# A vision transformer block on one core: both layernorms of a pair of groups move between the halves of the exponentials, with two sets of buffers, and 60 zero matmuls go out

## The chip, the cores and the metric

The kernel runs on one core of a Trainium2 chip. The metric is the device time of one execution in microseconds (us), the median of several runs. TensorE is called PE in the profile, VectorE DVE, ScalarE ACT, GpSimd POOL and SyncE SP.

## The reference, cut to what matters

64 images of 3x96x96 are cut into 36 patches of 768 numbers each; with a class token that is 37 tokens of 256 numbers per image. What is computed:

```
h = concat(cls_tok, patches @ W.T + b + pos)          # 64 x 37 x 256
n = (h - mean(h)) / sqrt(var(h) + 1e-5)               # first layernorm
q, k, v = n @ W_query.T, n @ W_key.T, n @ W_value.T   # 16 heads of 16, scaled
h = h + softmax(causal(q @ k.T)) @ v @ W_proj.T       # scaled
n = (h - mean(h)) / sqrt(var(h) + 1e-5)               # second layernorm
h = h + bf16(fp8(n) @ fp8(W_ffn).T * scale + bias)    # one scale for all of n
```

The fp8 scale of the last line is taken over all tokens of all images, so the work has two passes: everything up to the second layernorm for all images, then the last line.

## The kernel before, in words

Three images make a group of 111 tokens; there are 22 groups, the last with one image. Every engine has its program written out by hand, in order, and semaphores between the engines. In the first pass (`pass_one`) each engine runs `step(i, q)` for i from -4 to 23, and step i holds work of several groups: attention of group i, tokens and layernorm of groups i + 2 and i + 3, splitting of the patches of group i + 4, the output of group i - 1 and the second layernorm of group i - 2. Even and odd steps differ (`p = q % 2`, 0 in an even step): the products for queries and keys, and the layernorms that they read, are made for two groups at a time. The layernorms of groups i + 2 and i + 3 fall in an even step, the key and query products of both in the odd step behind it.

Products in full fp32 precision are made as three products of rounded parts: `x_high` (ScalarE, `round_patches`, L615) and `x_low` (GpSimd, `low_patches`, L799) are the parts of the patches, `probs_high` (ScalarE, `exponentials`, L672) and `probs_low` (GpSimd, `low_probs`, L821) those of the softmax numerators, and so on.

The first layernorm of a group passes through four engines. TensorE's `patches` (L354) makes the tokens in `bank[2]`; VectorE's `tokens` (L908) adds the bias and position into `tok[0]`, and `token_statistics` copies them into `h` (L914) and takes mean and variance (L915, L918). GpSimd's `inverse_deviation` (L782, L784) and `layernorm_shift` (L791, L793) make the factor `rstd[0]` and `shift` with four instructions on one column. ScalarE's `layernorm` (L621) makes `ln[p]` from `tok[0]`. TensorE's `turn_layernorms` (L333) transposes the two `ln` tiles of a pair into `bank[0]`, `copy_layernorms` (ScalarE, L634) and `low_layernorms` (VectorE, L894) split them, and `keys`, `queries` and `values` read them. There is one `tok[0]`, one `stats[0]`, one `shift`: `tokens` waits until the layernorm of the group before has read them (`wait(dve, ln_ready, g)`), and so does `layernorm_shift`. The second layernorm uses `tok[1]`, `stats[1]`, `rstd[1]`.

In an even step ScalarE runs one layernorm, the four exponentials of `exponentials(i)` (two for each half of the heads, b = 0 and 1), and the other layernorm. TensorE's `plain_scores(i + 1)` makes the scores of the next group in two halves; between them it runs `turn_layernorms`, ahead of which stand six zero matmuls (`keep_busy(bank[0], AWAIT_SHIFT)`, L504, products of a tile of zeros that nobody reads). The second half waits for the exponentials of the half b = 1, since they read the same PSUM. VectorE then takes `rest_of_values` (`v_rest`, L943, behind the rounding of the values on ScalarE, L652), the two `maxima` (L950) with `low_layernorms` between them, and in the odd step `sum_parts` (L990), the reciprocal, `high_max` (L882), `divide` (L1003) and `low_max` (L887). `low_max` releases `shifted_scores` of that step on TensorE (L454, L461), and `divide` releases `turn_attention` (L432).

```
# GpSimd, step(i, q), even steps: before
inverse_deviation(i + 2, 0, ...); layernorm_shift(i + 2)
low_patches(i + 4, p)
inverse_deviation(i - 2, 1, ...)
inverse_deviation(i + 3, 0, ...); layernorm_shift(i + 3)
low_probs(i)
```

SyncE loads the patches of group g into `x_sb[g % 2]` when `low_patches` of group g - 2 has read that tile.

## Time and profile before

| what | value |
|---|---|
| median of 3 runs | 342.41 us (342.03 to 342.65) |
| the profiled execution | 343.8 us, of which 342.0 us from its first to its last instruction |
| PE busy | 302.9 us (89%) |
| DVE busy | 266.1 us (78%) |
| POOL busy | 220.6 us (64%) |
| ACT busy | 163.8 us (48%) |
| mean granted clock of TensorE | 0.925 of 2.4 GHz |

The first pass ends at about 300 us; in the second pass, of about 40 us, the granted clock is at one half and TensorE is mostly idle. Busy shares are averages over both passes. A granted clock of 1.00 is 2.4 GHz and 0.50 is 1.2 GHz. In the timelines each row is one instruction or several like ones in a row: start and length in us, engine, line, operation, what it writes and reads, how many, and in brackets how long the engine was idle ahead of it and what released it.

### The profile page before, as it was taken

What the parts mean: (1) busy time and instruction counts of PE and PEld (TensorE: products, weight loads), DVE (VectorE), ACT (ScalarE), POOL (GpSimd) and SP (SyncE); (2) the same over time, 40 slices, a digit from 0 to 9 for tenths busy, and PEclk for the clock granted to TensorE, in tenths of its full rate; (3) what the DMA queues carried; (4) which work ended last, traced back from release to release, by engine and by line L of the source; (5) the groups of instructions that cost most, each with busy time, mean ns of one, the idle gap of its engine ahead of it and who ended that gap; (6) DMA issues with size and microseconds to landing.
All of it is one profiled execution on the core that took longest, in us unless ns stands there. A gap on an engine that the chain in (4) does not pass through costs nothing.

```text
span 342.0 us, 8260 instructions
## 1 busy us (share of the span) xinstructions
PE 302.9 (89%) x3120; PEld 241.8 (71%) x3120; DVE 266.1 (78%) x626; ACT 163.8 (48%) x276; POOL 220.6 (64%) x278
## 2 busy tenths in 40 slices
PE   7779996999999999999999999999999999625552
PEld 4657785988888788789789788887887876313331
DVE  3547499678798698697896887986986966689995
ACT  5327653346554653762664565546526633034420
POOL 8262858577777757957957877777477466225561
PEclk9989999699999999999999999999999999955555
DMA  7611110110110110110110101100000000001114
GB/s 250 206 51 39 43 40 4 40 41 2 43 42 0 42 43 2 41 42 3 43 42 0 49 34 42 40 2 3 3 3 0 2 2 3 0 0 51 55 53 126
DMA packets 7888, 13.05 MB, mean 38 GB/s; under 512 B 1309, under 2 KB 4138, under 8 KB 7850
## 3 DMA queue, kind: packets, MB, share of 16 engines
q1 hardware_dynamic: 7850, 12.53, 12.6%
q8 instruction: 25, 0.41, 0.5%
q14 instruction: 13, 0.11, 0.1%
HBM read 10.10 MB, written 2.42 MB: 37 GB/s over the span
## 4 chain that ended last, share of the span: by engine, by line
PE 70%; DVE 7%; POOL 7%; issue 7%; ACT 3%; DMA 2%; SPq 2%; POOLq 0%; DVEq 0%; ACTq 0%
PE bank L354 12%; PE scores L461 9%; PE bank L396 8%; PE bank L385 6%; PE scores L491 6%; PE scores L454 5%; PE bank L504 5%; PE bank L424 5%; PE bank L475 4%; PE scores L496 4%; POOL y_fp L859 4%; DMA x_sb<-x_groups 2%; PE bank L333 1%; PE bank L432 1%; POOL h L865 1%
## 5 line engine op out<-in xcount | busy, mean ns | idle before, releaser
L821 POOL TENSOR_TENSOR probs_low<-probs,probs_high 111x888 f16<-111x888 f32 (+1 forms) x44 | 80.2, 1842 | 2.7 <-ACT probs_high L672 2.7
L806 POOL TENSOR_TENSOR q_low<-q_full,q_high 128x444 fp32r<-128x444 f32 x22 | 26.3, 1199 | 29.5 <-DVE q_high L937 29.5
L950 DVE TENSOR_REDUCE row_max<-scores 111x8 f32<-111x888 f32 (+1 forms) x44 | 45.0, 1044 | 0.1
L782 POOL TENSOR_TENSOR var_eps<-mean_var,eps_col 111x1 f32<-111x1 f32 (+1 forms) x44 | 9.3, 212 | 52.4 <-DVE mean_var L918 27.2
L672 ACT ACTIVATE probs<-scores 111x888 f32<-111x888 f32 (+1 forms) x44 | 39.6, 900 | 3.0 <-PE scores L461 3.0
L672 ACT ACTIVATE probs_high<-scores 111x888 f16<-111x888 f32 (+1 forms) x44 | 39.8, 904 | 0.0
L354 PE MATMUL bank<-w_tok_high,x_high 128*111 128x256 f32 (+1 forms) x126 | 37.9, 301 | 1.4 <-DVE tok L908 1.3
L799 POOL TENSOR_TENSOR x_low<-x_sb,x_high 128x666 fp32r<-128x666 f32 (+1 forms) x22 | 35.1, 1597 | 2.0 <-ACT x_high L615 1.9
L354 PE MATMUL bank<-w_tok_low,x_high 128*111 128x256 f32 (+1 forms) x126 | 36.2, 287 | 0.0
L354 PE MATMUL bank<-w_tok_high,x_low 128*111 128x256 f32 (+1 forms) x126 | 36.1, 286 | 0.0
L504 PE MATMUL bank<-warm 128*111 128x444 bf16 x118 | 28.2, 378 | 1.3 <-POOL warm L759 1.3
L990 DVE TENSOR_REDUCE weighted<-bank 111x68 f32<-111x204 f32 (+1 forms) x88 | 27.2, 362 | 2.5 <-PE bank L385 2.4
L908 DVE TENSOR_TENSOR tok<-bank,row_add_sb 111x256 f32<-111x256 f32 (+1 forms) x22 | 9.3, 424 | 24.3 <-ACT ln L621 16.7
L659 ACT ACTIVATE attn_high<-bank 128x222 fp32r<-128x222 f32 (+1 forms) x22 | 7.8, 354 | 42.7 <-PE bank L432 42.7
L385 PE MATMUL bank<-v_parts,probs_high 111*128 111x51 bf16 (+1 forms) x352 | 24.1, 186 | 3.6 <-DVE v_rest L943 1.7
L461 PE MATMUL scores<-q_high,k_high 32*111 32x222 f32 (+1 forms) x176 | 27.3, 306 | 0.0
L784 POOL TENSOR_TENSOR rstd<-var_eps,minus_half 111x1 f32<-111x1 f32 (+1 forms) x44 | 25.0, 568 | 3.5
L385 PEld LDWEIGHTS bank<-v_parts,probs_high 111*128 111x128 f16 (+1 forms) x352 | 20.1, 96 | 8.7 <-issue 6.7
L491 PE MATMUL scores<-aux_keys_wide,aux_bf 40*111 40x444 bf16 (+1 forms) x88 | 25.2, 366 | 0.5 <-ACT probs_high L672 0.4
L615 ACT ACTIVATE x_high<-x_sb 128x666 fp32r<-128x666 f32 (+1 forms) x22 | 16.2, 738 | 19.1 <-PE bank L354 17.0
L859 POOL TENSOR_TENSOR y_fp<-y_sum,y_magic 111x512 bf16<-111x512 f32 x11 | 13.8, 1259 | 17.7 <-DVE y_sum L1156 17.7
L454 PE MATMUL scores<-aux_bf,aux_keys_wide 104*128 104x111 bf16 x352 | 25.2, 215 | 0.0
(143 smaller groups left out, 867.0 us busy)
## 6 DMA issues: line engine op xcount, KB each, us to landing
x_sb<-x_groups SPq DMA_DIRECT2D x22, 333.0 KB, 2.9
out<-h SPq DMA_DIRECT2D x10, 192.0 KB
w_tok_sb<-w_tok SPq DMA_DIRECT2D x2, 384.0 KB, 4.3
out<-h SPq DMA_DIRECT2D x10, 30.0 KB
w_q_sb<-w_q SPq DMA_DIRECT2D x1, 256.0 KB, 4.5
w_k_sb<-w_k SPq DMA_DIRECT2D x1, 256.0 KB, 8.0
w_v_sb<-w_v SPq DMA_DIRECT2D x1, 256.0 KB, 8.2
w_ffn_sb<-w_ffn SPq DMA_DIRECT2D x1, 256.0 KB, 7.2
```

Of the source, the lines that this page charges most:

```text
L354: mm = pe.matmul(bank[2][0:n, 0:DIM], xs[:, c, 0:n], ws[:, c, :], start=(c == 0 and k == 0), stop=(c == CHUNKS - 1 and k == 2))
L385: mm = pe.matmul(bank[out_bank][:, at:at + PARTS * VW], part[b][0:n, s * ROWS:s * ROWS + WIDE], v_parts[p][0:n, head, :, :], start=(part i ...
L396: mm = pe.matmul(bank[b][:, half * 2 * ROWS:(half + 1) * 2 * ROWS], ws[:, c, half * 128:(half + 1) * 128], ls[:, c, :, :], start=(half == ...
L454: pe.matmul(scores[b][:, s // 4, (s % 4) * ROWS:(s % 4 + 1) * ROWS], aux_keys_wide[:, at:at + WIDE], aux_bf[:, :], start=(s % 4 == 0), sto ...
L461: mm = pe.matmul(heads_of(b, j, half, n), ks[r:r + 32, half, p, 0:n], qs[r:r + 32, p, half, :, :], start=False, stop=(half == 1 and k == 2 ...
L491: pe.matmul(scores[b][0:n, j, 0:4 * ROWS], aux_bf[MASK_ROW:AUX, 0:n], aux_keys_bf[MASK_ROW:AUX, 0:4, :], start=True, stop=False, skip_grou ...
L504: pe.matmul(out_bank[0:ROWS, 0:4 * ROWS], warm[:, 0:ROWS], warm[:, :], start=True, stop=True)
L672: ins = act.activation(dst[:, :, 0:n].rearrange("p (j s) t -> p j s t", j=2), scores[b][0:n, :, 0:4 * ROWS].rearrange("p j (s t) -> p j s ...
L799: pool.tensor_tensor(x_low[p][:, :, 0:n], x_sb[p][:, :, 0:n], x_high[p][:, :, 0:n].bitcast(F32), ALU.subtract).then_inc(x_low_ready, 1)
L821: pool.tensor_tensor(slots_of(probs_low, b, n), probs[0:n, part, 0:n], slots_of(probs_high, b, n), ALU.subtract).then_inc(probs_low_ready, 1)
L859: pool.tensor_tensor(y_fp8[p][:, :, :].rearrange("p g d -> p (g d)"), y_sum[p][:, :], y_magic[p][:, :], ALU.subtract).then_inc(y_rounded, 1)
L950: dve.tensor_reduce(row_max[0:n, b * 8:(b + 1) * 8].rearrange("p (j s) -> p j s", j=2), scores[b][0:n, :, 0:4 * ROWS].rearrange("p j (s t) ...
```

## The change

- `tok`, `stats`, `mean_var`, `var_eps` and `rstd` have three buffers instead of two: 0 and 1 for the first layernorm of even and odd groups, `SECOND` = 2 for the second layernorm. `shift` and `minus_rstd` have two. So `tokens(g)` and `layernorm_shift(g)` wait for the layernorm of group g - 2 instead of that of g - 1.
- ScalarE: both layernorms of a pair stand between the two halves of the exponentials of the even step. Those of groups 0 and 1, where there are no exponentials, stand in step -2. `copy_layernorms` moves from the head of the odd step to the end of the even one, between `round_values` and `middle_values`.
- GpSimd: in even steps `low_patches(i + 4)` moves behind `low_probs(i)`, and the second layernorm's factor (`inverse_deviation(i - 2)`) stands between the two first ones. Odd steps keep their order.
- VectorE: in `token_statistics` the statistics stand ahead of the copy into `h`.
- TensorE: the six zero matmuls ahead of `turn_layernorms` go in all ten pairs that have them (60 of 146). All other zero matmuls stay.

The core of the diff:

```diff
-AWAIT_SHIFT = 6
...
-        tok = [sb(f"tok{k}", [ROWS, DIM]) for k in range(2)]
+        tok = [sb(f"tok{k}", [ROWS, DIM]) for k in range(3)]
...
-        shift = sb("shift", [ROWS, 1])
+        shift = [sb(f"shift{p}", [ROWS, 1]) for p in range(2)]
...
                 wait(pe, attn_low_ready, g - 2)
-                if isinstance(g, int) and g > 0:
-                    keep_busy(bank[0], AWAIT_SHIFT)
                 pe.wait_ge(ln_ready, g + 2)
...
                     ins.then_inc(exp_done, 1)
+                    if b == 0 and g % 2 == 0:
+                        pair_layernorms(g + 2)
+
+            def pair_layernorms(g):
+                for e in range(2):
+                    if g + e < GROUPS:
+                        layernorm(g + e, e)
...
-                if p == 1 and runs(i, 1):
-                    copy_layernorms(i + 1)
...
-                if p == 0 and runs(i, 2):
-                    layernorm(i + 2, 0)
                 if runs(i, 0):
                     exponentials(i)
-                if p == 0 and runs(i, 3):
-                    layernorm(i + 3, 1)
+                elif isinstance(i, int) and i == -2:
+                    pair_layernorms(0)
                 if runs(i, 1):
                     round_values(i + 1, 1 - p)
+                if p == 0 and runs(i, 2):
+                    copy_layernorms(i + 2)
+                if runs(i, 1):
                     middle_values(i + 1, 1 - p)
...
-                wait(pool, ln_ready, g)
...
+                wait(pool, ln_ready, g - 1)
...
                     inverse_deviation(i + 2, 0, aggr_done, eps_added, rstd_ready)
-                    layernorm_shift(i + 2)
-                late = isinstance(i, int) and i == -2
-                if runs(i, 4) and not late:
+                    layernorm_shift(i + 2, 0)
+                if p == 0 and runs(i, -2):
+                    inverse_deviation(i - 2, SECOND, aggr2_done, eps2_added, rstd2_ready)
+                if p == 0 and runs(i, 3):
+                    inverse_deviation(i + 3, 1, aggr_done, eps_added, rstd_ready)
+                    layernorm_shift(i + 3, 1)
+                if p == 1 and runs(i, 4):
                     low_patches(i + 4, p)
...
                     low_probs(i)
+                if p == 0 and runs(i, 4):
+                    low_patches(i + 4, p)
...
-                wait(dve, ln_ready, g)
-                dve.tensor_tensor(tok[0][0:n, :], bank[2][0:n, 0:DIM], row_add_sb[0:n, :], ALU.add).then_inc(h_added, 1)
+                wait(dve, ln_ready, g - 1)
+                dve.tensor_tensor(tok[g % 2][0:n, :], bank[2][0:n, 0:DIM], row_add_sb[0:n, :], ALU.add).then_inc(h_added, 1)
...
-                dve.tensor_copy(h[0:n, bass.ds(g, 1), :].rearrange("p g d -> p (g d)"), tok[0][0:n, :]).then_inc(h_kept, 1)
-                dve.bn_stats(stats[0][0:n, :], tok[0][0:n, :]).then_inc(stats_done, 1)
-                dve.wait_ge(row_add_ready, 1)
+                dve.bn_stats(stats[k][0:n, :], tok[k][0:n, :]).then_inc(stats_done, 1)
+                dve.tensor_copy(h[0:n, bass.ds(g, 1), :].rearrange("p g d -> p (g d)"), tok[k][0:n, :]).then_inc(h_kept, 1)
```

GpSimd, from the subtraction of the patches of an even step to that of the odd step behind it, before:

```order
L799 TENSOR_TENSOR x_low<-x_sb,x_high 128x666
L782 TENSOR_TENSOR var_eps<-mean_var,eps_col 111x1
L784 TENSOR_TENSOR rstd<-var_eps,minus_half 111x1
L782 TENSOR_TENSOR var_eps<-mean_var,eps_col 111x1
L784 TENSOR_TENSOR rstd<-var_eps,minus_half 111x1
L791 TENSOR_TENSOR minus_rstd<-rstd,minus_one 111x1
L793 TENSOR_TENSOR shift<-mean_var,minus_rstd 111x1
L821 TENSOR_TENSOR probs_low<-probs,probs_high 111x888 x2
L812 TENSOR_TENSOR v_parts<-v_rest,v_parts 111x16x16
L799 TENSOR_TENSOR x_low<-x_sb,x_high 128x666
```

The same place in the changed kernel (its lines are five higher):

```order
L787 TENSOR_TENSOR var_eps<-mean_var,eps_col 111x1
L789 TENSOR_TENSOR rstd<-var_eps,minus_half 111x1
L787 TENSOR_TENSOR var_eps<-mean_var,eps_col 111x1
L789 TENSOR_TENSOR rstd<-var_eps,minus_half 111x1
L796 TENSOR_TENSOR minus_rstd<-rstd,minus_one 111x1
L798 TENSOR_TENSOR shift<-mean_var,minus_rstd 111x1
L826 TENSOR_TENSOR probs_low<-probs,probs_high 111x888 x2
L804 TENSOR_TENSOR x_low<-x_sb,x_high 128x666
L817 TENSOR_TENSOR v_parts<-v_rest,v_parts 111x16x16
L804 TENSOR_TENSOR x_low<-x_sb,x_high 128x666
```

The first `x_low` now stands behind both `probs_low`, and only `v_parts` is between it and the second. The six small instructions ahead of `probs_low` are the two of the second layernorm and the four of the pair's second group, without a long one among them.

ScalarE, from the exponentials of an even step to the layernorm's transposed copy, before (the `ln` ahead of them belongs to the pair's first group):

```order
L621 ACTIVATE ln<-tok,shift,rstd 111x256
L672 ACTIVATE probs<-scores 111x888
L672 ACTIVATE probs_high<-scores 111x888
L672 ACTIVATE probs<-scores 111x888
L672 ACTIVATE probs_high<-scores 111x888
L621 ACTIVATE ln<-tok,shift,rstd 111x256
L652 ACTIVATE v_parts<-bank 111x16x16
L627 ACTIVATE v_parts<-v_rest 111x16x16
L634 ACTIVATE ln_high<-bank 128x444
L615 ACTIVATE x_high<-x_sb 128x666
```

The same place in the changed kernel:

```order
L671 ACTIVATE probs<-scores 111x888
L671 ACTIVATE probs_high<-scores 111x888
L620 ACTIVATE ln<-tok,shift,rstd 111x256 x2
L671 ACTIVATE probs<-scores 111x888
L671 ACTIVATE probs_high<-scores 111x888
L651 ACTIVATE v_parts<-bank 111x16x16
L633 ACTIVATE ln_high<-bank 128x444
L626 ACTIVATE v_parts<-v_rest 111x16x16
L614 ACTIVATE x_high<-x_sb 128x666
```

Both `ln` now stand between the second and third exponential, and `ln_high` stands ahead of the second `v_parts`, which waits for VectorE.

## Rows read from the trace of the kernel before

**Rows 1.** Busy time by stretch (us), one pair of steps; PEclk is the granted clock.
```profile
124.13:148.10 23.97, 23.79 (x271) 19.65 (x269) 19.75 (x51) 13.03 (x23) 17.86 (x22) 1.00 0.12 31
```

**Rows 2.** Timeline of PE, steps 8 and 9: start, us, line, op, operands.
```profile
137.01 0.27 PE L461 MATMUL scores<-q_high,k_low 32*111 32x222 f32 x2
...
141.05 1.33 PE L504 MATMUL bank<-warm 128*111 128x444 bf16 x6
142.28 0.60 PE L333 MATMUL bank<-ident_sb,ln 111*128 111x111 f32 x4
...
147.52 0.38 PE L396 MATMUL bank<-ln_low,w_q_high 128*128 128x222 f32 x2
...
148.10 0.57 PE L454 MATMUL scores<-aux_bf,aux_keys_wide 104*128 104x111 bf16 x8
```

**Rows 3.** Timeline of DVE, steps 8 and 9.
```profile
134.66 0.42 DVE L1003 TENSOR_TENSOR attn<-weighted,inv_sum 111x256 f32<-111x256 f32 x1
...
135.41 0.29 DVE L914 COPY h<-tok 111x256 f32<-111x256 f32 x1
...
142.54 0.42 DVE L943 TENSOR_TENSOR v_rest<-bank,v_parts 111x256 f32<-111x256 f32 x1 [1.11 <-ACT v_parts L652]
...
147.00 0.75 DVE L1003 TENSOR_TENSOR attn<-weighted,inv_sum 111x256 f32<-111x256 f32 x1
```

**Rows 4.** Timeline of POOL, steps 8 and 9.
```profile
136.40 0.19 POOL L782 TENSOR_TENSOR var_eps<-mean_var,eps_col 111x1 f32<-111x1 f32 x1 [1.70 <-DVE mean_var L918]
...
137.75 1.62 POOL L799 TENSOR_TENSOR x_low<-x_sb,x_high 128x666 fp32r<-128x666 f32 x1
139.31 0.26 POOL L782 TENSOR_TENSOR var_eps<-mean_var,eps_col 111x1 f32<-111x1 f32 x1
...
140.23 0.19 POOL L782 TENSOR_TENSOR var_eps<-mean_var,eps_col 111x1 f32<-111x1 f32 x1
...
141.54 3.72 POOL L821 TENSOR_TENSOR probs_low<-probs,probs_high 111x888 f16<-111x888 f32 x2
...
145.84 1.62 POOL L799 TENSOR_TENSOR x_low<-x_sb,x_high 128x666 fp32r<-128x666 f32 x1
```

**Rows 5.** Timeline of ACT, step 8.
```profile
137.84 0.60 ACT L621 ACTIVATE ln<-tok,shift,rstd 111x256 f32<-111x256 f32 x1 [1.38 <-POOL shift L793]
138.34 0.90 ACT L672 ACTIVATE probs<-scores 111x888 f32<-111x888 f32 x1
139.13 0.90 ACT L672 ACTIVATE probs_high<-scores 111x888 f16<-111x888 f32 x1
...
141.62 0.60 ACT L621 ACTIVATE ln<-tok,shift,rstd 111x256 f32<-111x256 f32 x1
```

**Rows 6.** Timeline of all engines, start of the kernel.
```profile
14.75 3.16 PE L504 MATMUL scores<-warm 128*111 128x444 bf16 x16
...
16.22 0.42 DVE L908 TENSOR_TENSOR tok<-bank,row_add_sb 111x256 f32<-111x256 f32 x1 [2.79 <-ACT ln L621]
...
17.74 0.54 POOL L782 TENSOR_TENSOR var_eps<-mean_var,eps_col 111x1 f32<-111x1 f32 x1 [2.88 <-DVE mean_var L918]
...
20.47 0.62 PE L333 MATMUL bank<-ident_sb,ln 111*128 111x111 f32 x4 [2.56 <-ACT ln L621]
...
24.41 0.76 PE L396 MATMUL bank<-ln_low,w_k_high 128*128 128x222 f32 x4
```

**Rows 7.** Busy time by stretch (us) where the granted clock changes.
```profile
10.70:14.10 3.40, 2.07 (x16) 1.88 (x17) 1.66 (x5) 1.10 (x3) 0.52 (x2) 1.00 0.85 299
17.50:20.90 3.40, 0.83 (x7) 0.43 (x6) 1.34 (x3) 0.60 (x1) 2.93 (x5) 1.00 0.03 10
20.90:24.30 3.40, 3.40 (x15) 2.75 (x14) 1.82 (x3) 1.94 (x4) 2.27 (x2) 0.50 0.34 100
55.00:58.40 3.40, 1.66 (x36) 1.47 (x35) 3.40 (x4) 0.83 (x2) 3.17 (x3) 1.00 0.00 0
58.50:65.30 6.80, 5.87 (x38) 5.29 (x34) 5.24 (x18) 0.89 (x3) 2.29 (x6) 0.50 0.00 1
```

More of the change, by code:

```diff
@@ L127, in vit_block @@
         x_low = [sb(f"x_low{p}", [128, CHUNKS, ROWS], F32R) for p in range(2)]
-        stats = [sb(f"stats{p}", [ROWS, 6]) for p in range(2)]
-        mean_var = [sb(f"mean_var{p}", [ROWS, 2]) for p in range(2)]
-        var_eps = [sb(f"var_eps{p}", [ROWS, 1]) for p in range(2)]
-        rstd = [sb(f"rstd{p}", [ROWS, 1]) for p in range(2)]
-        shift = sb("shift", [ROWS, 1])
+        stats = [sb(f"stats{p}", [ROWS, 6]) for p in range(3)]
+        mean_var = [sb(f"mean_var{p}", [ROWS, 2]) for p in range(3)]
+        var_eps = [sb(f"var_eps{p}", [ROWS, 1]) for p in range(3)]
+        rstd = [sb(f"rstd{p}", [ROWS, 1]) for p in range(3)]
+        shift = [sb(f"shift{p}", [ROWS, 1]) for p in range(2)]
         minus_one = sb("minus_one", [128, 1])
-        minus_rstd = sb("minus_rstd", [ROWS, 1])
+        minus_rstd = [sb(f"minus_rstd{p}", [ROWS, 1]) for p in range(2)]
         ln = [sb(f"ln{p}", [ROWS, DIM]) for p in range(2)]
@@ L234, in rows_of @@
             return LAST_ROWS if isinstance(g, int) and g == GROUPS - 1 else ROWS
+        SECOND = 2
         def runs(i, lead):
@@ L620, in layernorm @@
                 wait(act, t1_done, g if p == 0 else g - 1)
-                act.activation(ln[p][0:n, :], tok[0][0:n, :], ACT.Identity, bias=shift[0:n, 0:1],
-                               scale=rstd[0][0:n, 0:1]).then_inc(ln_ready, 1)
+                act.activation(ln[p][0:n, :], tok[p][0:n, :], ACT.Identity, bias=shift[p][0:n, 0:1],
+                               scale=rstd[p][0:n, 0:1]).then_inc(ln_ready, 1)
             def middle_values(g, p):
@@ L784, in inverse_deviation, with layernorm_shift @@
                 pool.tensor_tensor(rstd[q][0:n, :], var_eps[q][0:n, :], minus_half[0:n, :], ALU.pow).then_inc(ready, 1)
-            def layernorm_shift(g):
+            def layernorm_shift(g, p):
                 n = rows_of(g)
                 pool.wait_ge(rstd_ready, g + 1)
-                wait(pool, ln_ready, g)
-                pool.tensor_tensor(minus_rstd[0:n, :], rstd[0][0:n, :], minus_one[0:n, :], ALU.mult).then_inc(rstd_turned, 1)
+                wait(pool, ln_ready, g - 1)
+                pool.tensor_tensor(minus_rstd[p][0:n, :], rstd[p][0:n, :], minus_one[0:n, :], ALU.mult).then_inc(rstd_turned, 1)
                 pool.wait_ge(rstd_turned, g + 1)
-                pool.tensor_tensor(shift[0:n, :], mean_var[0][0:n, 0:1], minus_rstd[0:n, :], ALU.mult).then_inc(ln_shift_ready, 1)
+                pool.tensor_tensor(shift[p][0:n, :], mean_var[p][0:n, 0:1], minus_rstd[p][0:n, :], ALU.mult).then_inc(ln_shift_ready, 1)
             def low_patches(g, p):
@@ L829, in step @@
                     inverse_deviation(i + 2, 0, aggr_done, eps_added, rstd_ready)
-                    layernorm_shift(i + 2)
-                late = isinstance(i, int) and i == -2
-                if runs(i, 4) and not late:
-                    low_patches(i + 4, p)
-                if runs(i, -2):
-                    inverse_deviation(i - 2, 1, aggr2_done, eps2_added, rstd2_ready)
-                if p == 0 and runs(i, 3):
-                    inverse_deviation(i + 3, 0, aggr_done, eps_added, rstd_ready)
-                    layernorm_shift(i + 3)
-                if late:
-                    low_patches(i + 4, p)
+                    layernorm_shift(i + 2, 0)
[5 more added lines that the diff above has]
+                if p == 1 and runs(i, 4):
+                    low_patches(i + 4, p)
+                if p == 1 and runs(i, -2):
+                    inverse_deviation(i - 2, SECOND, aggr2_done, eps2_added, rstd2_ready)
                 if p == 1 and runs(i, 1):
@@ L959, in add_attention @@
                 hg = h[0:n, bass.ds(g, 1), :].rearrange("p g d -> p (g d)")
-                dve.tensor_tensor(tok[1][0:n, :], bank[1][0:n, 0:DIM], hg, ALU.add).then_inc(h2_added, 1)
+                dve.tensor_tensor(tok[SECOND][0:n, :], bank[1][0:n, 0:DIM], hg, ALU.add).then_inc(h2_added, 1)
             def second_statistics(g):
@@ L966, in second_statistics @@
                 dve.wait_ge(h2_added, g + 1)
-                dve.bn_stats(stats[1][0:n, :], tok[1][0:n, :]).then_inc(stats2_done, 1)
-                dve.tensor_copy(hg, tok[1][0:n, :]).then_inc(h2_kept, 1)
+                dve.bn_stats(stats[SECOND][0:n, :], tok[SECOND][0:n, :]).then_inc(stats2_done, 1)
+                dve.tensor_copy(hg, tok[SECOND][0:n, :]).then_inc(h2_kept, 1)
                 dve.wait_ge(row_add_ready, 1)
                 dve.wait_ge(stats2_done, g + 1)
-                dve.bn_aggr(mean_var[1][0:n, :], stats[1][0:n, :]).then_inc(aggr2_done, 1)
+                dve.bn_aggr(mean_var[SECOND][0:n, :], stats[SECOND][0:n, :]).then_inc(aggr2_done, 1)
             def second_layernorm(g):
@@ L976, in second_layernorm @@
                 ng = normed[0:n, bass.ds(g, 1), :].rearrange("p g d -> p (g d)")
-                dve.tensor_scalar(ng, tok[1][0:n, :], mean_var[1][0:n, 0:1], rstd[1][0:n, 0:1], ALU.subtract, ALU.mult).then_inc(normed_ready, 1)
+                dve.tensor_scalar(ng, tok[SECOND][0:n, :], mean_var[SECOND][0:n, 0:1], rstd[SECOND][0:n, 0:1], ALU.subtract, ALU.mult).then_inc(normed_ready, 1)
                 dve.wait_ge(normed_ready, g + 1)
```

4 lines of the change are left out of this document (2 added, 2 removed).

## The prediction

> **What bounds the kernel now.** I read the busy time by stretch first, then the timelines of all engines over one pair of steps, then the granted clock. A pair takes 23.97 us and ten of them make up most of the span; TensorE is busy for 23.79 us of it [rows 1]. Read alone, that says that TensorE is the bound and that whatever zero matmuls leave is gained. The timeline says otherwise. In an even step (8 here) TensorE runs six zero matmuls from 141.05, and the transposes of the layernormed tokens start at 142.28, as soon as the second layernorm (start 141.62, 0.60 us) has landed [rows 2, 5]. They cover a hole of 1.23 us. So the question is what sets the time between two marks: T, the end of the first half of the shifted scores in the even step (last pair of products at 137.01, one follows 0.11 later and takes 0.27: 137.39), and S, the start of the shifted scores of the odd step, 148.10 [rows 2]. From S to the next T TensorE runs without holes; from T to S it doesn't.
>
> Backwards from S: it waits for the softmax shift, which VectorE makes right behind the division L1003. That division takes 0.75 us in the odd step, 147.00 to 147.75, and 0.42 in the even one [rows 3]. The difference has a visible cause: GpSimd's `x_low` L799 runs from 145.84 to 147.46, and the division ends 0.29 us after it [rows 3, 4]. The division of the even step meets no such long subtraction. So two chains end at S together: ScalarE's (layernorm, four exponentials, layernorm, then the rounding of the values that `v_rest` at 142.54 waits for), and GpSimd's (the shift, two `probs_low`, `v_parts`, `x_low`).
>
> **The change in the even step, on GpSimd.** The copy into `h` now stands behind the statistics, so `mean_var` comes earlier by about the copy's 0.29 less its overlap: I take 0.2 [rows 3]. GpSimd starts at 136.2 instead of 136.40. The four small instructions of a layernorm take 1.35 (136.40 to 137.75), the two of the second layernorm 0.92 (139.31 to 140.23), the next four 1.31 (to 141.54) [rows 4]. `x_low` no longer stands between them, and the token add of group 11 doesn't wait for the layernorm of group 10. So the second shift is through at 136.2 + 1.35 + 0.92 + 1.31 = 139.78 instead of 141.54: 1.76 us earlier.
>
> **On ScalarE.** The exponentials of the first half start at 137.44, not behind a layernorm at 138.34; they stand 0.79 apart [rows 5], so the first layernorm starts at 139.02, takes 0.50 to the next start, and the second could at 139.52 but waits for its shift: 139.86 (0.08 behind GpSimd's next start, as at 141.62 against 141.54 [rows 4, 5]). Exponentials of the second half start at 140.36 and 141.15 and end at 142.05; the rounding of the values starts at 141.94. Before, it came 0.50 behind 141.62, at 142.12. VectorE's chain from `v_rest` to the division so starts 0.18 us earlier, not 1.2: the second layernorm moved from behind the exponentials to ahead of them, and `v_rest` waits for all.
>
> **Back on GpSimd.** The first `probs_low` (half of 3.72) runs from 139.78 to 141.64, the second waits for its exponentials until 142.1 and ends at 143.96. Now the moved `x_low` of group 12 follows, 1.62, then `v_parts` (4.30 from 141.54 to 145.84, less 3.72: 0.58), so `x_low` of group 13 starts at 146.16 and ends at 147.78 instead of 147.46 [rows 4]. The division, ready at 147.00 - 0.18 = 146.82, falls fully into it and ends 0.29 behind it, at 148.07 instead of 147.75. **S comes 0.3 us later per pair.** Bounds: the division free of this would end at 147.24 (0.5 gained); with a GpSimd chain 0.3 longer than mine it costs 0.6. I take 0.3, since every part of it is a row of this very stretch. Seven pairs (even steps 2 to 14) have both full subtractions: +2.1 us. In the first pair the exponentials start earlier by about what they lose to the second layernorm: 0. In the last two (groups 21 and on have one image or no patches) the division runs free and 0.18 each is gained: -0.4.
>
> The rule here is contention for SBUF between the two engines. The Trainium skill (GPSIMD Engine Reference, Key points) says that GpSimd shares its SBUF interfaces with VectorE, with contention for VectorE instructions of two SBUF inputs. If that sharing were even, the division would run at half speed, 0.84 us instead of 0.42, and end at 147.66, 0.1 earlier than before; the odd row speaks for more, since 0.46 us of overlap cost 0.33 [rows 3, 4].
>
> **Zero matmuls.** Sixty of 146 go (six in each of ten even steps). The transposes can start at 141.05, but the second half of the plain scores needs the exponentials that end at 142.05, and everything up to S hangs on VectorE. Removing them gives nothing by itself: TensorE's hole moves. It is idle about 0.5 us there and about 1.1 us in the odd step, from the end of the query products (147.52 + 0.38 [rows 2], some 0.9 earlier now) to the transposes of the attention.
>
> **The first pair of groups.** The token add of group 1 waited 2.79 us for the layernorm of group 0, until 16.22; its product is there when the zero matmuls begin, 14.75, so it runs at 14.9, 1.3 earlier, and the copy gives 0.2 more [rows 6]. GpSimd's chain moves from 17.74 to 16.2 and the transposes from 20.47 to 18.97: -1.5 us. TensorE's idle time ahead of them shrinks from 2.56 to 1.06 us (the zero matmuls end at 14.75 + 3.16). After the 2.56 the clock stood at 0.50, the 1.2 GHz level, for 3.4 us with TensorE always busy; after a stretch with 1.33 us idle (3.40 less 2.07) it stayed at 1.00 [rows 7]. So I expect no fall here. From the transposes to the key products at 24.41 it takes 3.94 us [rows 6], of which about 2 us are matmuls at the lower level: another -1.0. Together -2.5, with -1.3 to -2.7 as its ends.
>
> **The second fall of the clock.** In steps 1 and 2 TensorE is idle 1.74 us of one stretch and then runs at 0.50 for 6.8 us, busy for 5.87 [rows 7]. All of that now comes 2.5 us earlier, and which idle parts fall together changes. Ends: unchanged (0) and no fall (half of 5.87: -2.9). I take a stay as long as the first one, 3.4 us instead of 6.8: -1.5.
>
> **Sum.** -2.5 + 2.1 - 0.4 - 1.5 = -2.3 us. The profiled execution took 343.8 us (342.0 in the span, 1.8 around it), so 341.5 there. Its 343.8 lies 1.4 above the median of the runs, 342.41; the difference carries over: **340.1 us**.
>
> **The rivals.**
> - Shorter contention: the division shares evenly, or GpSimd's chain ends 0.4 earlier. Then a pair gains 0.1 instead of losing 0.3: 7 x 0.4 = 2.8 less, 337.3. For it: nothing but the tightness of 0.3 in 24. Against: the 0.75.
> - The second fall goes altogether: 338.7. The second fall stays as it is: 341.6. For either: 1.74 us idle led to a fall and 1.33 did not; the stretch in question will hold about 1.6.
> - GpSimd's chain is longer: small instructions on GpSimd next to VectorE's copies stretch (0.54 instead of 0.19 at 17.74 [rows 6]). At 0.6 per pair, 342.2.
> - The other side: without its zero matmuls TensorE's clock falls in each pair, at the 1.1 us hole in the odd step. [...] Each fall is at least 3.4 us at half speed, 1.7 us lost, in nine pairs: 15 us, 355. The hole is shorter than the one that was kept, which speaks against it. The Trainium skill (TensorE: Matmul & The Clock Gate, Why this matters for your kernels) warns of idle gaps between bursts of matmuls only where they are longer than any in this kernel's loop; by that rule this rival would have no price at all. The fall that followed 1.74 us of idle time disagrees, so it keeps a chance.
>
> **Numbers.** Chances: forecast 0.30; shorter contention 0.17; no second fall 0.18; second fall unchanged 0.15; longer chain 0.12; clock lost per pair 0.08. The range of 337.2 to 343.0 takes in all but the last and what lies beyond the longer chain. A measurement of this kernel tells 0.2%, 0.7 us, from no change. The first three cases are faster by more, and so is half of the fourth: 0.72. The rest of it and the longer chain are the same: 0.18. Slower: 0.10.
>
> **What would show it.** Right: the layernorms back to back between the exponentials, the second waiting for its shift; two `x_low` around `v_parts` in GpSimd's timeline, and a division in the odd steps over 1.1 us that ends 0.3 behind the second `x_low`; pairs of 24.2 to 24.3 us; the first transposes near 19.0 and no lower clock there. Wrong: pairs shorter than 23.9 (the division free), or a granted clock below 1.00 between 70 and 290 us.

## The result and the profile after

| | before | changed kernel |
|---|---|---|
| median, lowest and highest of 20 runs each | 343.0 us (341.85 to 344.49) | 344.58 us (342.89 to 351.58) |
| ratio, 95% interval | | **1.0034 (1.0018 to 1.0051)** |
| profiled execution, its span | 343.8, 342.0 us | 343.51, 341.7 us |
| mean granted clock there | 0.925 | 0.905 |

The change makes the kernel slower by some 1.2 us (0.6 to 1.7), where 2.3 us less were forecast. Medians here are over all runs, while the ratios leave out runs more than 1.5% above the fastest of the same kernel, such as four of the changed kernel's at 348.1 to 351.58 us. The profiled execution lies 1.1 below the median, so it looks faster than the one before: one trace is not the verdict.

Busy time by stretch in the changed kernel, the pair of steps that answers to [rows 1] (stretch, us, then busy us of PE, its weight loads, DVE, ACT and POOL, the granted clock):

```profile
122.34:146.56 24.22, 22.55 (x265) 18.90 (x263) 19.74 (x51) 14.39 (x25) 17.93 (x22) 1.00 0.11 30
```

The pair is 0.25 longer than the 23.97 of before, at full clock. TensorE does 1.24 us less in it (the six zero matmuls) and is idle for 1.67 instead of 0.18. The same pair in its timelines, ACT and POOL first [rows 4, 5], then DVE and PE [rows 3, 2]:

```profile
136.26 0.90 ACT L671 ACTIVATE probs_high<-scores 111x888 f16<-111x888 f32 x1
137.05 0.60 ACT L620 ACTIVATE ln<-tok,shift,rstd 111x256 f32<-111x256 f32 x1
138.01 0.60 ACT L620 ACTIVATE ln<-tok,shift,rstd 111x256 f32<-111x256 f32 x1 [0.36 <-POOL shift L798]
138.52 0.89 ACT L671 ACTIVATE probs<-scores 111x888 f32<-111x888 f32 x1
139.31 0.90 ACT L671 ACTIVATE probs_high<-scores 111x888 f16<-111x888 f32 x1
140.10 0.40 ACT L651 ACTIVATE v_parts<-bank 111x256 bf16<-111x256 f32 x1
```

```profile
137.79 0.19 POOL L798 TENSOR_TENSOR shift<-mean_var,minus_rstd 111x1 f32<-111x1 f32 x1
137.93 1.87 POOL L826 TENSOR_TENSOR probs_low<-probs,probs_high 111x888 f16<-111x888 f32 x1
140.29 1.88 POOL L826 TENSOR_TENSOR probs_low<-probs,probs_high 111x888 f16<-111x888 f32 x1 [0.48 <-ACT probs_high L671]
142.12 1.61 POOL L804 TENSOR_TENSOR x_low<-x_sb,x_high 128x666 fp32r<-128x666 f32 x1
143.68 0.68 POOL L817 TENSOR_TENSOR v_parts<-v_rest,v_parts 111x256 bf16<-111x256 f32 x1
144.32 1.60 POOL L804 TENSOR_TENSOR x_low<-x_sb,x_high 128x666 fp32r<-128x666 f32 x1
```

```profile
132.81 0.41 DVE L1008 TENSOR_TENSOR attn<-weighted,inv_sum 111x256 f32<-111x256 f32 x1
...
140.53 0.42 DVE L948 TENSOR_TENSOR v_rest<-bank,v_parts 111x256 f32<-111x256 f32 x1 [1.74 <-ACT v_parts L651]
...
144.90 1.30 DVE L1008 TENSOR_TENSOR attn<-weighted,inv_sum 111x256 f32<-111x256 f32 x1
```

```profile
135.14 0.28 PE L460 MATMUL scores<-q_high,k_low 32*111 32x222 f32 x2
...
139.15 0.60 PE L332 MATMUL bank<-ident_sb,ln 111*128 111x111 f32 x4
140.26 0.58 PE L490 MATMUL scores<-aux_keys_wide,aux_bf 40*111 40x444 bf16 x2 [0.51 <-ACT probs_high L671]
...
146.26 0.41 PE L431 MATMUL bank<-ident_sb,attn 111*128 111x111 f32 x2 [1.10 <-DVE attn L1008]
146.56 0.57 PE L453 MATMUL scores<-aux_bf,aux_keys_wide 104*128 104x111 bf16 x8
```

Read them from the bottom. S (146.56) waits for the division's chain, and TensorE stood idle 1.10 us for it. The division L1008 takes 1.30 instead of 0.75 us; it began 0.58 after GpSimd's second `x_low` and ended at 146.20, 0.28 behind its end at 145.92. In the even step, with no long subtraction beside it, it takes 0.41. T falls at 135.52 here (135.14 and 0.38 as in the rows of before), 1.87 earlier than the 137.39 the prediction counted from. With 1.87 added:

| us, on the clock of before | forecast | measured |
|---|---|---|
| `probs_low` starts (second shift through) | 139.78 | 139.80 |
| second layernorm starts | 139.86 | 139.88 |
| rounding of the values starts | 141.94 | 141.97 |
| first `x_low` starts | 143.96 | 143.99 |
| second `x_low` starts, ends | 146.16, 147.78 | 146.19, 147.79 |
| division starts, ends | 146.82, 148.07 | 146.77, 148.07 |
| S | 148.42 | 148.43 |

Now where the two profiled executions stand apart, at the start of the shifted scores (L454, L453) of odd steps and of step 0:

| us | before | changed | difference |
|---|---|---|---|
| step 0 starts | 35.50 | 34.20 | -1.30 |
| step 1 to step 3 | 28.79 | 27.64 | -1.15 |
| step 3 to 19, eight pairs | 190.93 | 192.45 | +1.52 |
| its first six pairs | 23.83, 23.96, 23.97, 23.96, 23.97, 23.97 | 24.17, 24.22, 24.22, 24.30, 24.27, 24.28 | +1.80 |
| its last two pairs | 23.78, 23.49 | 23.38, 23.61 | -0.28 |
| step 19 to 21 | 20.50 | 20.65 | +0.15 |

So the loop did what was forecast, and the start gave less. The granted clock falls between 70 and 120 us, where it stays at 1.00 in both profiled executions of the kernel before; the prediction had named that as a sign of being wrong. The clearest two stretches:

```profile
65.50:68.92 3.42, 2.71 (x33) 1.63 (x32) 1.48 (x3) 3.34 (x7) 2.94 (x2) 1.00 0.00 0
68.92:72.33 3.41, 3.41 (x32) 3.31 (x30) 3.09 (x8) 0.38 (x1) 3.41 (x4) 0.50 0.15 21
```

It does so four times between 48 and 120 us, 3.4 us each. The pairs that hold such a fall are no longer than those without one (24.17 and 24.22, against 24.22 to 24.30): TensorE works at half speed while S waits for GpSimd and the division anyway. VectorE is late itself in them, so that less of `x_low` is left when the division starts: it takes 0.66 us (from 96.97) and 0.56 us (from 121.36) there.

### The profile page after: what moved, and what is told of

It is laid out like the page before. It is cut to its first block, busy times and chain, and to the rows that moved or that the text cites. A ratio compares the mean times of both kernels' runs of the same rounds, so it can differ in the third digit from the quotient of the medians.

```text
span 341.7 us, 8125 instructions
## 1 busy us (share of the span) xinstructions
PE 294.5 (86%) x3060; PEld 238.2 (70%) x3060; DVE 263.7 (77%) x626; ACT 164.8 (48%) x276; POOL 222.2 (65%) x278
## 4 chain that ended last, share of the span: by engine, by line
PE 67%; DVE 12%; issue 7%; POOL 6%; ACT 3%; DMA 3%; SPq 1%; POOLq 0%; DVEq 0%; ACTq 0%
PE bank L353 13%; PE scores L460 10%; PE scores L490 7%; PE scores L453 6%; PE bank L423 6%; PE scores L495 5%; PE bank L474 5%; PE bank L384 4%; PE bank L395 4%; POOL y_fp L865 4%; DMA row_pos_sb<-row_pos 3%; DVE row_max L955 3%; DVE weighted L995 2%; ACT probs_high L671 2%; PE bank L503 2%
## 5 line engine op out<-in xcount | busy, mean ns | idle before, releaser
L671 ACT ACTIVATE probs_high<-scores 111x888 f16<-111x888 f32 (+1 forms) x44 | 39.1, 888 | 0.0
L804 POOL TENSOR_TENSOR x_low<-x_sb,x_high 128x666 fp32r<-128x666 f32 (+1 forms) x22 | 35.8, 1628 | 1.6 <-ACT x_high L614 1.5
L789 POOL TENSOR_TENSOR rstd<-var_eps,minus_half 111x1 f32<-111x1 f32 (+1 forms) x44 | 26.4, 600 | 3.5
L384 PE MATMUL bank<-v_parts,probs_high 111*128 111x51 bf16 (+1 forms) x352 | 25.5, 190 | 1.1 <-issue 0.5
L948 DVE TENSOR_TENSOR v_rest<-bank,v_parts 111x256 f32<-111x256 f32 (+1 forms) x22 | 9.3, 423 | 21.8 <-ACT v_parts L651 21.3
L384 PEld LDWEIGHTS bank<-v_parts,probs_high 111*128 111x128 f16 (+1 forms) x352 | 21.2, 99 | 5.9 <-issue 2.9
L384 PE MATMUL bank<-v_parts,probs_low 111*128 111x51 bf16 (+1 forms) x352 | 25.0, 188 | 0.0
L453 PE MATMUL scores<-aux_bf,aux_keys_wide 104*128 104x111 bf16 x352 | 24.8, 213 | 0.0
```

The costliest lines, as they stand in the source:

```text
L384: mm = pe.matmul(bank[out_bank][:, at:at + PARTS * VW], part[b][0:n, s * ROWS:s * ROWS + WIDE], v_parts[p][0:n, head, :, :], start=(part i ...
L453: pe.matmul(scores[b][:, s // 4, (s % 4) * ROWS:(s % 4 + 1) * ROWS], aux_keys_wide[:, at:at + WIDE], aux_bf[:, :], start=(s % 4 == 0), sto ...
L671: ins = act.activation(dst[:, :, 0:n].rearrange("p (j s) t -> p j s t", j=2), scores[b][0:n, :, 0:4 * ROWS].rearrange("p j (s t) -> p j s ...
L789: pool.tensor_tensor(rstd[q][0:n, :], var_eps[q][0:n, :], minus_half[0:n, :], ALU.pow).then_inc(ready, 1)
L804: pool.tensor_tensor(x_low[p][:, :, 0:n], x_sb[p][:, :, 0:n], x_high[p][:, :, 0:n].bitcast(F32), ALU.subtract).then_inc(x_low_ready, 1)
```

## The experiments

The theory: a pair is longer because of the odd step's `x_low` beside the division. The rivals: the missing zero matmuls do it, through the clock; or the new order itself does. "S to S" below is from odd step to odd step.

**1. The zero matmuls alone out of the kernel before** (`e1`).

```diff
-                if isinstance(g, int) and g > 0:
-                    keep_busy(bank[0], AWAIT_SHIFT)
```

> The kernel before, without the six zero matmuls ahead of the transposes of a pair; nothing else changed. Theory A (the pair is set by GpSimd's and ScalarE's chains, zero matmuls fill a hole): pairs of steps stay at 23.97 us, the transposes stay where the layernorm puts them, and the time is within 0.3% of the kernel before. The granted clock is lower than 0.925 only if the hole of 1.5 us now costs it. Theory B (the slower time of the changed kernel comes from the missing zero matmuls by way of the clock): granted clock near 0.90 and a time 1 to 3 us over the kernel before, as in the changed kernel.

Measured: 361.71 us (353.09 to 363.19, 6 runs), ratio 1.0301 (1.0262 to 1.0340). Busy time by stretch of this kernel:

```profile
93.60:97.04 3.44, 2.15 (x17) 1.33 (x16) 2.11 (x7) 3.07 (x5) 3.10 (x7) 1.00 0.36 99
97.04:103.87 6.83, 6.83 (x57) 5.88 (x56) 4.81 (x11) 1.49 (x3) 4.56 (x4) 0.50 0.16 43
```

TensorE is idle 1.29 us of a stretch, and then stays at 0.50 for 6.83 us in which it is busy all the time. This comes back in every pair, 3.4 or 6.8 us long: S to S 24.98 to 26.68. Two of the six runs took 353.1 and 353.6 us and four took 361.7 to 363.2, of which the profiled one (362.04) is one. So the cover that looked like waste is worth 10.3 us by the ratio, which takes the two alone, and 18.7 at the median of all six; neither theory had expected so much. The mean granted clock is low in all six, 0.877 and 0.882 in the two and 0.848 to 0.854 in the four, against 0.915 to 0.93 in the kernel before.

**2. The zero matmuls back into the changed kernel** (`e2`).

```diff
                 wait(pe, attn_low_ready, g - 2)
+                if isinstance(g, int) and g > 0:
+                    keep_busy(bank[0], 6)
                 pe.wait_ge(ln_ready, g + 2)
```

> The changed kernel with its six zero matmuls back in each pair. Theory A: the zero matmuls (1.2 us) now stand where the transposes could start, but the second half of the scores waits for exponentials that end about 1.1 us later, so they push TensorE by some 0.7 us against the changed kernel, and S still waits for the division: pairs stay at 24.3 us, time within 0.2% of the changed kernel. Theory B: granted clock back at 0.92 or more, time 1 to 3 us under the changed kernel, and the spread of its times back to that of the kernel before.

Measured: 343.98 us (342.4 to 345.95, 12 runs), ratio 1.0034 (1.0012 to 1.0055). The clock is at 1.00 from 63 us to the end of the first pass, and yet the pairs are 24.18 to 24.30, the division 1.32. So the missing zero matmuls do not lengthen the pair, and the theory holds against the clock. By the ratios they cost the changed kernel nothing (1.0034 with them and without); what they change is the spread (highest run 351.58 without, 345.95 with them), and with it the median over all runs, by 0.6 us.

**3. The even step's `x_low` back ahead of `probs_low`** (`e3`; the odd one stays beside the division).

```diff
-                if p == 1 and runs(i, 4):
+                if runs(i, 4):
                     low_patches(i + 4, p)
...
-                if p == 0 and runs(i, 4):
-                    low_patches(i + 4, p)
```

> The changed kernel with the x_low of the even step ahead of the two probs_low instead of behind them; the shifts still come first. Theory A: x_low fills the wait of the second probs_low for its exponentials (about 0.5 us) in part, so the x_low of the odd step ends about 0.45 us earlier and with it the division: pairs of 23.8 us, 3 us under the changed kernel. The division still takes over 0.9 us. Theory B: no change, since no matmul and no layernorm moves.

Measured: 345.41 us (342.85 to 351.05, 12 runs), ratio 1.0050 (1.0021 to 1.0080). That is not the 3 us under the changed kernel that were expected. Its profiled execution is the longest of the twelve (351.05). One of its eight pairs from step 3 on has no fall of the clock: it takes 23.49, the division there 0.78, and TensorE is idle 1.03 us of it instead of 1.67. The seven others are 24.55 to 26.10 and each holds a fall (from 117, 144, 168, 192, 219, 243 and 267 us). So the pair without a fall had become shorter and the kernel had not. A fall has less idle time to hide in here; that this alone makes it cost is argued, not shown. The mean granted clock is 0.863 to 0.903 in all twelve runs, so falls are no matter of the profiled execution alone.

**4. The odd step's `x_low` behind the second layernorm's factor, which comes after the division** (`e4`).

```diff
-                if p == 1 and runs(i, 4):
-                    low_patches(i + 4, p)
                 if p == 1 and runs(i, -2):
                     inverse_deviation(i - 2, SECOND, aggr2_done, eps2_added, rstd2_ready)
+                if p == 1 and runs(i, 4):
+                    low_patches(i + 4, p)
```

> The changed kernel with the x_low of the odd step behind the second layernorm's factor of that step, so behind the division, in GpSimd's idle time. Theory A (the division is held by that x_low): the division takes 0.42 us in every step, S comes 0.8 us earlier in each of seven pairs, pairs of 23.5 us, about 6 us under the changed kernel, 4 to 5 under the kernel before. Rival C (ScalarE's chain sets the pair and the division's 1.3 us is only a symptom): division 0.42 but pairs of 24.0 us or more. Theory B: no change.

Measured: 341.20 us (339.31 to 344.34, 12 runs), ratio 0.9956 (0.9923 to 0.9990), the division 0.41 us. S to S is 23.24 to 23.28 where the clock holds and 24.2 to 26.0 where it falls, which is why the kernel gained 1.9 us over the one before and not the 4 to 5 that were expected. The overlap is the cause of the longer pair: without it the pair is 1.0 shorter. A fall here (busy time by stretch):

```profile
110.49:113.90 3.41, 2.87 (x21) 1.74 (x21) 0.84 (x3) 3.01 (x6) 2.85 (x4) 1.00 0.00 0
113.90:117.30 3.40, 3.40 (x40) 3.13 (x39) 3.07 (x6) 1.07 (x2) 3.40 (x3) 0.50 0.00 0
```

Only 0.54 us of idle time stand ahead of it, less than the 1.33 that the kernel before was allowed [rows 7].

**5 and 6. Number 4 with three and with six zero matmuls** ahead of the transposes (`e5`, `e6`; the edits of 2 and 4 together).

> The changed kernel with the x_low of the odd step behind the division, and three zero matmuls ahead of the transposes of each pair. Theory A plus the clock: the trace without the zeros had pairs of 23.25 us where the clock stayed at 1.00 and 24.35 where it fell; the second half of the scores waits about 0.6 us for the exponentials anyway, so three zero matmuls (0.56 us) cost nothing, and they keep the clock: pairs of 23.3 us throughout, 338 to 339.5 us, 4 us under the kernel before. Rival: three are too few, clock falls stay and the time is that of no zeros (341).

> The same with six zero matmuls. They end about 0.6 us behind the exponentials that the scores wait for, so TensorE starts the second half of the scores that much later; VectorE's first maximum doesn't wait for it, its second does. If VectorE is what sets S, pairs of 23.3 us as with three; if TensorE, up to 23.9. The clock stays at 1.00 in every pair.

Measured: 338.71 us (337.01 to 339.96) and **338.15 us** (337.39 to 339.67), 6 runs each; ratios 0.9861 (0.9819 to 0.9902) and 0.9851 (0.9815 to 0.9888). All pairs but the first and last are 23.34 to 23.41, with no fall behind 65 us. The zero matmuls are worth 2.5 and 3.0 us to version 4. In the timelines of the version with six, DVE and PE:

```profile
144.61 0.41 DVE L1010 TENSOR_TENSOR attn<-weighted,inv_sum 111x256 f32<-111x256 f32 x1
```

```profile
138.86 1.33 PE L505 MATMUL bank<-warm 128*111 128x444 bf16 x6
140.03 0.55 PE L334 MATMUL bank<-ident_sb,ln 111*128 111x111 f32 x4
...
144.97 0.39 PE L397 MATMUL bank<-ln_low,w_q_high 128*128 128x222 f32 x2
145.19 0.35 PE L433 MATMUL bank<-ident_sb,attn 111*128 111x111 f32 x2
145.38 0.56 PE L455 MATMUL scores<-aux_bf,aux_keys_wide 104*128 104x111 bf16 x8
```

The transposes of the attention follow the query products without idle time: S no longer waits for VectorE, and TensorE's own work is the bound.

**7. The kernel before, with the odd step's `x_low` behind the factor** (`e7`).

```diff
-                if runs(i, 4) and not late:
+                if p == 0 and runs(i, 4) and not late:
                     low_patches(i + 4, p)
...
                     inverse_deviation(i - 2, 1, aggr2_done, eps2_added, rstd2_ready)
+                if p == 1 and runs(i, 4):
+                    low_patches(i + 4, p)
```

> The kernel before with one edit: the x_low of the odd step behind the second layernorm's factor, so behind the division. Theory A: the division takes 0.42 instead of 0.75 us, S comes 0.33 earlier in the six pairs that had 0.75: pairs of 23.63 us, 2 us under the kernel before. Rival C (another chain sets S): division 0.42, pairs of 23.96.

Measured: 341.17 us (339.21 to 343.17, 12 runs), ratio 0.9939 (0.9912 to 0.9966), S to S 23.63 to 23.67 (the last pair 23.50), the division 0.41. The 0.33 that the division had lost before the change [rows 3] comes back in full.

**8. The kernel before with three zero matmuls instead of six** (`e8`, `AWAIT_SHIFT = 3`).

> The kernel before with three instead of six zero matmuls ahead of the transposes of a pair. They leave a hole of about 0.7 us there. If what holds the clock is that the hole is filled in full, it falls as without zeros (361 us); if half of it is enough, the time is that of the kernel before, pairs of 23.97 us.

Measured: 343.77 us (341.68 to 347.82, 12 runs), ratio 1.0001 (0.9968 to 1.0033), the six pairs 23.85 to 23.98. In the profiled execution three hold the clock as six do. But four of the twelve runs took 347.05 to 347.82 us, at a mean granted clock of 0.902 to 0.911, and are not in the ratio; of the 23 runs of the kernel before beside it the longest took 344.74. So three hold the clock most of the time, and that they do as well as six is not shown.

**9. The buffers and the order of the statistics** (`e9`): two sets for the first layernorm, and the statistics ahead of the copy; every other order and all zero matmuls are those of before.

```diff
-                wait(dve, ln_ready, g)
-                dve.tensor_tensor(tok[0][0:n, :], bank[2][0:n, 0:DIM], row_add_sb[0:n, :], ALU.add).then_inc(h_added, 1)
+                wait(dve, ln_ready, g - 1)
+                dve.tensor_tensor(tok[g % 2][0:n, :], bank[2][0:n, 0:DIM], row_add_sb[0:n, :], ALU.add).then_inc(h_added, 1)
...
-                wait(pool, ln_ready, g)
+                wait(pool, ln_ready, g - 1)
...
-                dve.tensor_copy(h[0:n, bass.ds(g, 1), :].rearrange("p g d -> p (g d)"), tok[0][0:n, :]).then_inc(h_kept, 1)
-                dve.bn_stats(stats[0][0:n, :], tok[0][0:n, :]).then_inc(stats_done, 1)
...
+                dve.bn_stats(stats[k][0:n, :], tok[k][0:n, :]).then_inc(stats_done, 1)
+                dve.tensor_copy(h[0:n, bass.ds(g, 1), :].rearrange("p g d -> p (g d)"), tok[k][0:n, :]).then_inc(h_kept, 1)
```

> The changed kernel with every order of the kernel before put back (ScalarE, GpSimd, zero matmuls); only the buffers and the waits that go with them, and the statistics ahead of the copy, stay. It isolates the term of the first pair of groups. If that term is what the forecast made it: 2.5 us under the kernel before. If, as the traces so far suggest (start of the first shifted scores 35.1 us on average in four traces with one buffer, 34.3 in six with two), it is 0.8: about 0.8 us under it. Pairs of steps 23.9 to 24.0 us either way, since the second shift still stands behind x_low.

Measured: 340.34 us (339.56 to 342.37, 12 runs), ratio 0.9917 (0.9891 to 0.9944), S to S 23.70 to 23.73 in the six pairs. Both the gain, 2.9 us, and the shorter pair are more than was expected. In its timelines, POOL and DVE:

```profile
133.28 0.19 POOL L783 TENSOR_TENSOR var_eps<-mean_var,eps_col 111x1 f32<-111x1 f32 x1 [1.50 <-DVE mean_var L918]
...
134.60 1.62 POOL L800 TENSOR_TENSOR x_low<-x_sb,x_high 128x666 fp32r<-128x666 f32 x1
...
142.05 0.68 POOL L813 TENSOR_TENSOR v_parts<-v_rest,v_parts 111x256 bf16<-111x256 f32 x1
142.68 1.63 POOL L800 TENSOR_TENSOR x_low<-x_sb,x_high 128x666 fp32r<-128x666 f32 x1
```

```profile
134.84 1.52 DVE L916 COPY h<-tok 111x256 f32<-111x256 f32 x1
...
143.83 0.76 DVE L1003 TENSOR_TENSOR attn<-weighted,inv_sum 111x256 f32<-111x256 f32 x1
```

The division still ends 0.28 behind `x_low` (144.59 against 144.31), but the whole chain ends 0.25 earlier in the pair. Most of that is not the buffers' doing. GpSimd's first small instruction of the even step starts 0.29 us behind the start of the shifted scores of that step (133.28 against 132.99), and 0.50 behind it in the kernel before (136.40 [rows 4] against 135.90). From it to the start of the odd step's `x_low` it takes 9.40 us here and 9.44 before, with no wait in between. So 0.21 of the 0.25 is the statistics' new place ahead of the copy. The token add of the second group, which the buffers do move (1.0 us behind the start of the shifted scores instead of 2.6), lies off this chain. Neither edit was run without the other. Together they are the good part of the change, and they need none of its new orders on ScalarE and GpSimd.

**10 and 11. The kernel before and the changed one once more**, one execution each (`e10`, `e11`), for the spread of the start.

> The kernel before, a second profile. If the falls of the clock in steps 1 and 2 are set by when the chip looks and not by the program, the stretch from S of step 1 to S of step 3 (28.8 us in the first trace) comes out differently, anywhere between 26.6 and 29.0, with pairs of 23.97 us behind it. If the program sets them, 28.8 again.

> The changed kernel, a second profile. Pairs of 24.2 to 24.3 us where the clock stays at 1.00. The clock falls again in some pairs (four in the first trace); if these falls are what spreads its times, the time goes with their number: up to 349 us for eight of them, 343 for none to four.

Measured: 344.81 us both. Before: pairs 23.96 to 23.97 again from step 5 to step 15, and step 1 to step 3 in 28.89 us with its fall from 59.2 to 66.1, where it had been 28.79 and 58.50 to 65.30. That is what was expected if the program sets the falls. Changed: 24.17 to 24.42 again up to step 15, but the falls of the clock lie elsewhere (from 141.50, 165.40, 189.29 and, for 6.8 us, 260.97), and the last one makes a pair of 26.11 out of 23.61.

**12. Version 9 with the odd `x_low` behind the factor** (`e12`, the edits of 7 and 9 together).

> The two sets of buffers alone, with the order of the kernel before in the pair (first layernorm ahead of the exponentials, second behind them) and its six zero matmuls, and the odd step's x_low behind the second inverse deviation. If the order of the layernorms between the exponentials and the missing zero matmuls brought nothing of the gain of the behind-the-division version with six zeros (338.15 us), the pair takes 23.71 (buffers alone) less 0.33 (what this order gave in the kernel before: 23.96 to 23.63) = 23.4 us and the kernel about 338 us, division 0.42 us. Rival: the new order of the exponentials is needed for the gain; then the pair stays at 23.6 or more and the kernel at 339.7 or more.

Measured: 338.15 us (336.28 to 340.85, 6 runs), ratio 0.9872 (0.9830 to 0.9914). Busy time by stretch, one pair:

```profile
118.71:142.10 23.39, 23.38 (x270) 19.67 (x269) 20.07 (x51) 13.03 (x22) 17.88 (x22) 1.00 0.11 31
```

TensorE is busy for all of the 23.39, and this time that does mean that it is the bound. The order of before does as well as the new one: the layernorms between the exponentials add nothing to version 9's edits. The best median is 338.15 us, by either way.

## Why the prediction was wrong

**Right: the bound, and the seven pairs (+2.1).** S hung on the division, and it took the forecast course to 0.05 us at every step of the table above. The six pairs behind step 3 gave +1.80, 0.30 each; version 2 shows it without a fall of the clock, 4 and 7 show that the overlap is what is paid for. The seventh, step 1 to step 3, holds falls of the clock in the profiled execution of either kernel. In `e11` it holds none, and the division there takes 1.31 us (from 71.72), as in the others.

**Nearly right: the last two pairs (-0.4).** -0.28 in the profiled executions, but as -0.40 and +0.12 and not as 0.18 each; the stretch behind them lost 0.15. In the second of the two TensorE was busy for 23.22 of the 23.49 us before, so the division was not what held it. In the changed kernel it is idle 1.02 us of the 23.61, of which it waits 0.72 for the exponentials.

**Failed: the first pair of groups (-2.5).** -1.30 in the profiled executions: the first token add comes 0.59 later than before, from it to the second it takes 0.42 less (1.3 were forecast), the copy gives 0.2 (as forecast), and from the transposes to step 0 it takes 1.27 less (1.0 forecast). The step that failed is "its product is there when the zero matmuls begin, 14.75, so it runs at 14.9". In the changed kernel (busy time by stretch, then DVE):

```profile
14.30:17.71 3.41, 3.41 (x16) 2.80 (x15) 1.22 (x5) 2.18 (x4) 0.79 (x4) 0.50 0.20 74
```

```profile
12.57 0.42 DVE L914 TENSOR_TENSOR tok<-bank,row_add_sb 111x256 f32<-111x256 f32 x1
...
16.39 0.42 DVE L914 TENSOR_TENSOR tok<-bank,row_add_sb 111x256 f32<-111x256 f32 x1 [2.58 <-PE bank L353]
```

The layernorm no longer releases the second token add, but TensorE does: its products for group 1 can start only when the first add has read their bank (at 13.15), run at half speed from 14.30 and end at 16.36. From the first to the second add it is 3.82 us, against 4.24 before, where the first add is

```profile
11.98 0.42 DVE L908 TENSOR_TENSOR tok<-bank,row_add_sb 111x256 f32<-111x256 f32 x1
```

and the second stands in [rows 6]. Over 14 profiled executions this distance is 4.24, 4.25, 4.28, 4.28 and 4.76 in the five with one set of buffers. In the nine with two it is 2.95 and 2.96 where the clock stood at 1.00 during these products (12 and 4), which is the forecast's 14.9 on the clock of before; it is 3.82 in the one above, and 4.19 to 4.77 in the six others, which had a half-speed stretch over them. So the buffers' 1.3 us were had in full in two executions out of nine. The profile of before happened to be one at full clock there. In two of the five with one set (1 and 7) the second add waited for TensorE's products already, so that there was little wait for the layernorm to remove. The copy's 0.2 came every time (add to transposes 4.05 instead of 4.25).

The -1.0 for the clock behind the transposes came too, but it is no gain over a usual execution of before: from the transposes to step 0 it is 13.77 in three of the five kernels with one set as well, and 15.03 and 15.15 in the other two. The prediction's reason fits all 14: TensorE was idle 2.56 and 2.61 us ahead of the transposes in the two that had this fall, and at most 1.09 us in the twelve that had not; nothing was run to show it apart. All in all step 0 starts at 35.26 on average of the five (34.59 to 36.07) and at 34.2 of the nine (33.26 to 35.13): -1.0, about half of it this fall, which two of the five had and none of the nine.

**Failed: the second fall (-1.5).** Step 1 to step 3 took -1.15 in the profiled executions, but not with the one shorter fall that was forecast: the clock fell twice there, near 48.5 and at 68.92. In the second execution of the changed kernel (`e11`) it did not fall there at all, and the stretch still took 27.49 us, since S waited for a division of 1.31 us. So even no fall saves 1.3 us here and not the prediction's 2.9, which priced the clock as if TensorE alone set the time. With no fall and no overlap it is 26.59 to 26.67 (5, 4 and 12). The kernel before had its fall alike both times (28.79 and 28.89); its variants have 27.25 to 29.01, kernels with two sets 26.59 to 29.01. So the places of the falls differed between two executions of the changed kernel, and from version to version. Whether they can differ in the kernel before is open; one profile can't carry a term on them in another kernel.

The two terms together show in the medians, as the kernel's gain less that of its eight pairs. Two sets with zero matmuls: 2.9 - 1.8 (version 9), 5.0 - 3.9 (6), 4.4 - 3.7 (5), 4.5 - 3.7 (12), and for version 2 a loss of 0.9 with 1.65 lost in the pairs. That is 0.7 to 1.1 us each time, instead of 4.0. Of the 4.5 us between the forecast's 340.1 and the median of 344.58, another 0.6 is the baseline: 342.41 was the median of three runs of before, 343.0 that of twenty.

**Failed: "Removing them gives nothing by itself".** True of the pair's length, not of the clock. The rival on the other side had the right mechanism: the clock falls where the zero matmuls are gone. What was held against it, that the hole is shorter than the one that was kept, did not protect it: the clock fell after 0.54 (version 4), after 0.71 (the changed kernel, 65.50 to 68.92) and after 1.29 (version 1), and held after 1.33 [rows 7]. Its price of 15 us was wrong for the changed kernel, where the longer GpSimd chain hides most falls: by the ratios nothing there, 2.5 to 3.0 us in version 4, and 10.3 us or more in version 1. The Trainium skill (TensorE: Matmul & The Clock Gate, Why this matters for your kernels) warns of idle gaps between matmul bursts that are longer than any in these stretches; here the clock fell all the same, and the measurement decides.

**The sum as measured:** -0.9 for all that lies outside the eight pairs and +1.5 to +1.65 for these make +0.6 to +0.75, against 1.2 (0.6 to 1.7) by the ratio. The rest is within the interval; how much of it is the clock, these runs don't tell.

## What to carry to other kernels

Before a gain is read off a wait in the start of a kernel, ask whether what is late next was itself at full clock in that one profile; look at a second execution, or keep the gain out of the forecast. Zero matmuls that cover a hole earn their place by keeping the clock, even where taking them out makes no chain longer. Take them out, or some of them, only with several runs that show it: three instead of six kept the ratio at 1.0001, and yet four runs in twelve lay 2.3 us and more above the longest of the kernel before beside them. Place a long subtraction of GpSimd behind the short VectorE instruction that the chain waits for: that single move was worth 2.1 us here, and with version 9's edits 4.5. Where a chain starts at one small result, as GpSimd's at the statistics, put the copy that nobody waits for behind it: 0.2 us in each pair.

## What the runs showed of the hardware

- The division, a VectorE instruction with two inputs in SBUF, does not share evenly with GpSimd's `x_low`. It takes 0.41 us alone and 0.52 to 1.32 us beside it, and it ended 0.27 to 0.29 us behind it each time, whether 0.24 or 1.04 us of `x_low` were left when it started. The Trainium skill (GPSIMD Engine Reference, Key points) names contention between the two engines for such an instruction, and the trace agrees: its size is what is left of GpSimd's instruction. The copy into `h`, with one input, shows the same: in version 9 it took 1.52 us from 134.84 instead of 0.28, and ended 0.14 behind an `x_low` that ran from 134.60 to 136.22.
- The same removal of 60 zero matmuls cost 10.3 us by the ratio (18.7 at the median), 3.0 us, and nothing clear in three kernels with the same products. What the clock goes by is not settled by these runs: idle time in the stretch ahead does not order them.
- Half speed of TensorE can be free: in the changed kernel pairs with a 3.4 us fall took 24.17 and 24.22 us, those without 24.22 to 24.30.
